# Attention loop of a post-norm layer: query norm moved one unit later and joined with the key norm, states in order, outputs' products in two passes

## The edit

The query's sums of squares are taken one iteration later, together with the sums of the next unit's keys, into one PSUM bank; one clamp, one logarithm and one exponential serve both. The gate's matmuls no longer wait for the clamp. VectorE's order in an iteration becomes: mask, scan, state steps 0 and 1, key decay, state steps 2 and 3, clamp, query decay, output scale. Within a step the addition now stands before the scaling. ScalarE takes the norms' root before the query's square, and GpSimd scales the values before it makes the low part of the query's squares. The outputs' eight products run as four with the scores and then four with the state.

```diff
@@ tensor, gate(u)
-                if u >= 2:
-                    pe.wait_ge(key_ncl, u - 1)
@@ tensor, in place of query_norm(u) and key_norm(u)
+            def norms(u):
+                pe.wait_ge(nrm_cl, u)
+                if u and has_q(u - 1):
+                    pe.wait_ge(qry_lo, qn(u))
+                    for p in range(4):
+                        pe.matmul(ps_n[:, p:p + 1], SQQ.bitcast(BF16)[:, 256 * p + 1:256 * p + 256:2], c_ones[:, 0:1],
+                                  start=True, stop=False, skip_group_check=True)
+                        mm = pe.matmul(ps_n[:, p:p + 1], SQL[:, p * 128:(p + 1) * 128], c_ones[:, 0:1],
+                                       start=False, stop=True, skip_group_check=True)
+                if u < NU:
+                    pe.wait_ge(key_sq, u + 1)
+                    for p in range(unit(u)[3] // 128):
+                        mm = pe.matmul(ps_n[:, 4 + p:5 + p], SQK[:, p * 128:(p + 1) * 128],
+                                       c_ones[:, 0:1], start=True, stop=True, skip_group_check=True)
+                mm.then_inc(nrm_mm)
@@ outs(u)
                 for p in range(4):
                     ps_ = slice(p * 128, (p + 1) * 128)
-                    pe.matmul(ps_o[:, ps_], AM[:, ps_], VS[u % 2][:, ps_], start=True, stop=False)
+                    pe.matmul(ps_o[:, ps_], AM[:, ps_], VS[u % 2][:, ps_], start=(p == 0), stop=False,
+                              skip_group_check=True)
+                for p in range(4):
+                    ps_ = slice(p * 128, (p + 1) * 128)
                     pe.wait_ge(st_dec, 4 * m + p + 1)
-                    mm = pe.matmul(ps_o[:, ps_], QD[m % 2][:, ps_], TS[:, ps_], start=False, stop=True)
+                    mm = pe.matmul(ps_o[:, ps_], QD[m % 2][:, ps_], TS[:, ps_], start=False, stop=True,
+                                   skip_group_check=True)
@@ tensor's loop
                     scores(u)
-                    query_norm(u)
...
                     if has_q(u + 1):
                         query(u + 1)
-                    key_norm(u + 1)
+                if u >= -1:
+                    norms(u + 1)
@@ scalar's loop
-                    if has_q(u):
-                        query_rnorm(u)
...
-                if 0 <= u + 1 < NU:
-                    if has_q(u + 1):
-                        query_square(u + 1)
-                    key_rnorm(u + 1)
+                if u >= -1:
+                    rnorm(u + 1)
+                if 0 <= u + 1 < NU and has_q(u + 1):
+                    query_square(u + 1)
@@ gpsimd's loop
+                    scale_v(u + 1)
                     if has_q(u + 1):
                         low_part(u + 1)
-                    scale_v(u + 1)
@@ vector's loop
                     score_mask(u)
-                    query_clamp(u)
...
                 if u >= 0:
-                    state_sums(u)
+                    for p in range(2):
+                        add_state(u, p)
+                        if has_q(u):
+                            scale_state(u, p)
                 if 0 <= u + 1 < NU:
                     key_decay(u + 1)
-                if 0 <= u + 1 < NU:
-                    if has_q(u + 1):
-                        query_decay(u + 1)
-                    key_clamp(u + 1)
+                if u >= 0 and has_q(u):
+                    for p in range(2, 4):
+                        add_state(u, p)
+                        scale_state(u, p)
+                if u >= -1:
+                    clamp(u + 1)
+                if 0 <= u + 1 < NU and has_q(u + 1):
+                    query_decay(u + 1)
                 if u >= 0 and has_q(u):
                     out_scale(u)
```

More of the change, by code:

```diff
@@ L91, in build_program @@
                                                    sem("key_tr"), sem("key_tt"))
-        key_nmm, key_ncl, key_nln, key_rk, val_rk = (sem("key_nmm"), sem("key_ncl"), sem("key_nln"),
-                                                     sem("key_rk"), sem("val_rk"))
+        val_rk = sem("val_rk")
         qry_mm, qry_sq, qry_lo, qry_dec = sem("qry_mm"), sem("qry_sq"), sem("qry_lo"), sem("qry_dec")
-        qry_nmm, qry_ncl, qry_nln, qry_rn = sem("qry_nmm"), sem("qry_ncl"), sem("qry_nln"), sem("qry_rn")
+        nrm_mm, nrm_cl, nrm_ln, nrm_r = sem("nrm_mm"), sem("nrm_cl"), sem("nrm_ln"), sem("nrm_r")
         sc_mm, sc_mask, kv_mm, st_add, st_dec = (sem("sc_mm"), sem("sc_mask"), sem("kv_mm"),
@@ L136, in build_program @@
         OST = [take16(512), take16(512)]
-        RN = take32(4)
-        RS = take32(4 * 128)
+        RS = [take32(4 * 128), take32(4 * 128)]
         PP = [take32(8).rearrange("p (n k) -> p n k", k=2) for _ in range(3)]
         PX = [take32(4), take32(4)]
-        RK = [take32(4), take32(4)]
-        c_keep = take32(520)
+        NR = [take32(8), take32(8)]
+        c_keep = below[:, 0:1040].bitcast(F32)
         ST = [stg[:, k * 1024:(k + 1) * 1024] for k in range(6)]
@@ L224, in qp, with norm_cols, norms_read @@
             return h * PT + max(r - NTP, 0)
+        def norm_cols(u):
+            return (0 if u and has_q(u - 1) else 4), (4 + unit(u)[3] // 128 if u < NU else 4)
+        def norms_read(u):
+            return u + 1 if u and has_q(u - 1) else u
         def halves(ap):
@@ L382, in low_part @@
                 pool.wait_ge(qry_sq, m + 1)
-                if m:
-                    pool.wait_ge(qry_nmm, m)
+                pool.wait_ge(nrm_mm, norms_read(u))
                 pool.tensor_tensor(SQL, SQQ, SQQ.bitcast(BF16)[:, 1:1024:2],
@@ L404, in scale_v @@
                     pool.wait_ge(v_ev, 2 * NTA)
-                pool.wait_ge(key_rk, u + 1)
+                pool.wait_ge(nrm_r, u + 1)
                 if u >= 2:
@@ L410, in scale_v @@
                 pool.tensor_tensor(VS[u % 2].rearrange("p (t n) -> p t n", n=128)[:, 0:np_, :], v3,
-                                   RK[u % 2][:, 0:np_].unsqueeze(2).broadcast_to([128, np_, 128]),
+                                   NR[u % 2][:, 4:4 + np_].unsqueeze(2).broadcast_to([128, np_, 128]),
                                    ALU.mult).then_inc(val_rk)
@@ L619, in _ @@
             pe.wait_ge(key_tt, NU)
-            pe.wait_ge(key_ncl, NU)
+            pe.wait_ge(nrm_cl, NU + 1)
             pe.wait_ge(qry_sq, NQ)
             pe.wait_ge(qry_dec, NQ)
-            pe.wait_ge(qry_ncl, NQ)
             pe.wait_ge(o_ev, NQ)
@@ L680, in pair_decay @@
                     act.wait_ge(dec_x, u - 1)
-                    act.wait_ge(st_dec, 4 * qn(u - 1))
                 act.activation(PP[u % 3][:, 0:np_, :], f, AF.Exp, bias=0.0, scale=-1.0).then_inc(dec_p)
@@ L686, in key_square @@
                 act.wait_ge(key_mm, u + 1)
-                if u:
-                    act.wait_ge(key_nmm, u)
+                act.wait_ge(nrm_mm, u)
                 act.activation(SQK[:, 0:n], ps_k[:, 0:n], AF.Square, bias=0.0, scale=1.0).then_inc(key_sq)
@@ L693, in query_square @@
                 act.wait_ge(qry_dec, m + 1)
-                if m:
-                    act.wait_ge(qry_nmm, m)
+                act.wait_ge(nrm_mm, norms_read(u))
                 act.activation(SQQ, ps_q[:, 0:512], AF.Square, bias=0.0, scale=1.0).then_inc(qry_sq)
@@ L703, in key_turned, with rnorm @@
                 act.activation(KT[:, 0:n], ps_t[:, 0:n], AF.Copy, bias=0.0, scale=1.0).then_inc(key_tt)
[L706 to L720, removed]
+            def rnorm(u):
+                a, b = norm_cols(u)
+                act.wait_ge(nrm_cl, u + 1)
+                act.activation(NR[u % 2][:, a:b], NR[u % 2][:, a:b], AF.Ln, bias=0.0, scale=1048576.0).then_inc(nrm_ln)
+                act.wait_ge(nrm_ln, u + 1)
+                act.activation(NR[u % 2][:, a:b], NR[u % 2][:, a:b], AF.Exp, bias=cstv[:, 3:4],
+                               scale=-0.5).then_inc(nrm_r)
             def mean_a(i):
@@ L883, in score_mask, with clamp @@
                 v.tensor_tensor(AM, ps_s[:, 0:512], c_tri[:], ALU.mult).then_inc(sc_mask)
[L885 to L894, removed]
+            def clamp(u):
+                a, b = norm_cols(u)
+                v.wait_ge(nrm_mm, u + 1)
@@ L895, in key_clamp @@
                 if u >= 2:
                     v.wait_ge(val_rk, u - 1)
[L897 to L923, removed]
@@ new lines, in clamp, with add_state @@
+                    v.wait_ge(o_ev, qn(u - 2))
+                v.tensor_scalar(NR[u % 2][:, a:b], ps_n[:, a:b], 1e-24, None, ALU.max).then_inc(nrm_cl)
+            def add_state(u, p):
+                s, n = unit(u)[1], unit(u)[3]
+                k = pn(u) + p
+                old = RS[u % 2][:, p * 128:(p + 1) * 128]
+                new = RS[u % 2][:, (p + 1) * 128:(p + 2) * 128] if p + 1 < n // 128 else RS[(u + 1) % 2][:, 0:128]
+                if p == 0:
+                    v.wait_ge(kv_mm, u + 1)
+                    v.wait_ge(dec_x, u + 1)
+                if p + 1 == n // 128:
+                    v.wait_ge(st_dec, 4 * qn(u))
+                if k:
+                    v.wait_ge(st_add, k)
```

(18 more changed lines are left out.)

## The program it belongs to

```python
# attention: per head, a linear recurrence with a decay for each key column
q = l2norm(x @ Wq); k = l2norm(x @ Wk); v = x @ Wv
alpha = sigmoid(x @ Wg)
S = alpha[..., None] * S + k[..., None] * v[None, :]
o = S^T q
x = layernorm(x + o @ Wo)
# feed-forward with rounded activations and ternary weights
w_scale = 1 / max(mean(|w|), 1e-5); w_q = clip(round(w * w_scale), -1, 1) / w_scale
h = gelu(act_quant(rmsnorm(x)) @ w1_q); y = act_quant(rmsnorm(h)) @ w2_q
x = layernorm(x + y)
```

## The kernel as it stood

| | before |
|---|---|
| median of the runs | 1070.42 us |
| the profiled execution's own time | 1073.88 us |
| its span, slowest core (first to last instruction) | 1072.3 us |
| busy in the span: TensorE, VectorE, ScalarE, GpSimd | 81%, 69%, 48%, 14% |
| attention loop, about | 110 to 518 us |
| granted TensorE clock in the 50 us windows of 110 to 510 us | 0.81 to 0.91 |
| granted TensorE clock, 560 us to the end | 0.99 |
| share of 16 DMA engines busy, 110 to 510 us | 0.40 to 0.76 |

### Its profile

The page is one execution under the profiler, slowest core; times in us unless marked ns, Lnnn a source line. Parts: engine busy times, 40 slices in busy tenths (PEclk is TensorE's granted clock), DMA queues, the critical chain, the costliest instruction groups (busy, mean ns, idle before and its releaser), DMA issues.

```text
span 1072.3 us, 17101 instructions; the slowest of 8 cores (1059.6 to 1072.3 us)
## 1 busy us (share of the span) xinstructions
PE 873.4 (81%) x4640; PEld 405.9 (38%) x4692; DVE 735.9 (69%) x1484; ACT 512.6 (48%) x904; POOL 153.6 (14%) x196
## 2 busy tenths in 40 slices
PE   2993877676777776776149899999999999999996
PEld 0441433333334333333014344444444444444442
DVE  0036666676668665666237898888889888888882
ACT  0333757676667565665114444453454345435441
POOL 4000221322133222222010000000000000000000
PEclk9997879898878898889569899999999999999999
DMA  9999757686767556443931334344234434511323
GB/s 131 149 260 314 218 150 177 181 195 160 189 163 185 128 139 120 132 118 83 215 77 40 79 79 80 78 99 96 61 81 99 86 76 96 99 37 43 69 65 93
DMA packets 175405, 132.39 MB, mean 123 GB/s; under 512 B 146256, under 2 KB 153552, under 8 KB 175184
## 3 DMA queue, kind: packets, MB, share of 16 engines
q1 hardware_dynamic: 142032, 116.09, 41.5%
q0 software_dynamic: 33280, 15.21, 12.7%
HBM read 108.72 MB, written 12.58 MB: 113 GB/s over the span
## 4 chain that ended last, share of the span: by engine, by line
PE 59%; issue 12%; DMA 11%; DVE 9%; ACT 5%; POOL 1%; DVEq 1%; SPq 0%; ACTq 0%; POOLq 0%
PE pt L605 21%; PE ps L596 20%; PE ps L461 7%; DMA stg<-w1t 6%; PE ps L586 5%; DMA xT<-xdm 4%; DVE work L922 3%; PE ps L471 3%; ACT stg L734 2%; DVE work L875 1%; PE ps L482 1%; PE ps L536 1%; DMA xT<-od 1%; ACT work L703 1%; DVE work L915 1%
## 5 line engine op out<-in xcount | busy, mean ns | idle before, releaser
L596 PE MATMUL ps<-tern,xT 128*128 128x512 fp8e4 x1024 | 231.5, 385 | 18.2 <-DMA xT<-xT 12.9
L596 PEld LDWEIGHTS ps<-tern,xT 128*128 128x128 bf16 x1024 | 101.2, 99 | 144.2 <-issue 27.5
L461 PE MATMUL ps<-xT,wts 128*128 128x512 bf16 (+1 forms) x310 | 88.8, 440 | 43.4 <-DVE work L897 41.6
L605 PE MATMUL pt<-tern,vt 128*128 128x512 fp8e4 x512 | 111.8, 379 | 0.0
L434 POOL TENSOR_TENSOR work<-work,stg 128x1024 f32<-128x1024 f32 x16 | 38.0, 2374 | 455.3 <-DVE work L1042 455.3
L1060 DVE SCALAR_TENSOR_TENSOR vt<-ps,scp,stg 128x512 f32<-128x512 f32 x128 | 89.7, 740 | 18.3 <-PE ps L596 18.0
L938 DVE TENSOR_REDUCE wmp<-stg 128x1 f32<-128x1024 f32 x35 | 42.5, 1215 | 76.3 <-DMA stg<-w1t 76.3
L447 PE MATMUL ps<-tern,xT 128*128 128x512 bf16 x283 | 65.7, 393 | 20.7 <-DMA xT<-xdm 18.2
L779 ACT ACTIVATE vt<-vt 128x1024 f32<-128x1024 f32 x64 | 66.0, 1053 | 31.6 <-DVE vt L1060 31.4
L1066 DVE TENSOR_REDUCE sct<-vt 128x1 f32<-128x1024 f32 x64 | 77.3, 1211 | 1.2 <-ACT vt L779 1.2
L471 PE MATMUL ps<-xT,wts 128*128 128x512 bf16 (+1 forms) x298 | 74.8, 398 | 2.4 <-issue 1.5
(11 more groups left out here) (128 smaller groups left out, 1370.2 us busy)
## 6 DMA issues: line engine op xcount, KB each, us to landing
stg<-w1t SPq DMA_DIRECT2D x64, 512.0 KB, 8.4
stg<-w2t SPq DMA_DIRECT2D x64, 512.0 KB, 4.2
wts<-xtm SPq DMA_DIRECT2D x16, 512.0 KB, 4.2
xT<-xdm POOLq DMA_DIRECT2D x4, 1024.0 KB, 35.7
od<-work SPq DMA_DIRECT2D x32, 128.0 KB, 4.7
out<-work SPq DMA_DIRECT2D x8, 512.0 KB, 2.9
out<-stg SPq DMA_DIRECT2D x8, 512.0 KB, 3.3
tern<-wv POOLq DMA_DIRECT2D x2, 1024.0 KB, 16.1
```

Of the source, the lines that this page charges most:

```text
L461: mm = pe.matmul(ps_g[:, 0:n], WG[h % 2][:, c * 128:(c + 1) * 128], xres[c][:, t0:t0 + n], start=(c == 0), stop=(c == DC - 1))
L596: mm = pe.matmul(ps[s % 4][:, 0:512], N1T[t % 2][:, c * 128:(c + 1) * 128], tern[:, c * 4096 + s * 512:c * 4096 + (s + 1) * 512], start=(c ...
L605: mm = pe.matmul(ps_z[half], N2F[t % 2][bb][:, c2 % 8 * 128:(c2 % 8 + 1) * 128], tern[:, 32768 + c2 * 1024 + half * 512:32768 + c2 * 1024 ...
```

## Timing with the edit

New time over old: 0.9585, so faster.

The kernel after takes 1027.07 us (median of 4 runs, 1025.72 to 1030.26) against 1071.43 us for the kernel before on the same chip (the median of four runs by now): ratio 0.9585, 95% interval 0.9552 to 0.9617, 44 us less. The forecast was 1052 us with a range of 1038 to 1066: the direction held, the size did not.

A forecast was written before the change was run, and what follows sets the result against it. The prediction took a ring of waits through TensorE, ScalarE and VectorE, no full engine, to bound the attention loop. Freeing the gate from clamp and query decay, 28 us cut to 18 us, gave 1052 us, range 1038 to 1066.

The forecast's parts named there:

- four state steps: VectorE's state updates in the attention loop, counted as one link of the bounding chain; no gain claimed from their order.
- the ring of waits: Attention loop, 40 units in some 400 us: gate, ScalarE, keys, state products, state steps, decays and clamp bound it, no full engine.
- Clamp and query decay leave the ring: Before the next gate on VectorE: 0.75 us a unit no longer waited for, 28 us over 40 units, cut to 18 us.
- ScalarE would end last in half the units: Before the gate's exponential: gain 0.2 us there, 0.6 to 0.7 us where gate matmuls end last; 0.45 x 40 = 18 us.
- and then the gate: After the last state step (497.94): key decay, query decay and clamp until 499.21, then the gate's matmuls.
- The query norm's stall for GpSimd, 3.7 us, small: TensorE's wait at the query norm goes too, 3.7 us, claimed to be small.
- ScalarE's time before the gate's exponential: Root, query square and decays: 2.8 us after a last state step 0.6 us later, 3.4 against 3.6, gain 0.2 us.

## Looking back

### Why the prediction was wrong

**The main cause.** The kernel gained 44 us where 18 us had been forecast. Some 18 to 20 us of it come from a term that the prediction did not have: the order of addition and scaling inside VectorE's four state steps. With everything else of the change in place but the state block left as before, the kernel took 1043.7 us (ratio 0.9733). With the addition put ahead of the scaling, and nothing else, it took 1023.8 us (ratio 0.9566); the kernel after, which has the key decay between the steps as well, took 1027.1 us. The new order put alone into the kernel before made it 1044.5 us (ratio 0.9745), 27 us less by itself. The other 28 us come from the rest of the change. The 1043.7 us of the kernel without the new order lie inside the forecast range of 1038 to 1066 us, but by another sum than the prediction's, as the terms below show; that would have been luck in part.

**Step that failed: "four state steps" taken as a fixed length.** The prediction counted the steps into the ring of waits, the closed chain of steps on TensorE, ScalarE and VectorE that one unit after another has to go through, and never asked how they are spaced. It put the change of their order at nothing, without a reason. Before, a scaling needs the state that the addition right ahead of it has written. It starts 0.45 us after that addition starts, while the addition starts 0.26 us after the scaling, which it does not depend on: 0.71 us a step. With the addition first, the scaling of the same step needs only the state of the step before, and the next addition needs the one two operations back. Every start is 0.26 us after the last (the key decay, where it stands between two steps, aside), 0.52 us a step. Three gaps of 0.2 us in 32 units with queries make 19 us by these rows, and 18 to 20 us were measured. The timeline of the kernel before showed both spacings side by side; the prediction read only the last addition of it.

The Trainium skill, in "VectorE: DVE Perf Modes", section "The DRAIN you can't avoid", says of a semaphore after each of eight copies in a row that it "costs nothing extra here", and its section "Rules for kernel authors" advises for chained operations to save operations and not semaphores. This case's rows, on operations of 0.34 us, differ: the wait for the operation directly ahead costs 0.19 us (0.45 against 0.26 us from start to start), and the same number of operations and semaphores ran 20 us faster in another order. The measurement decides.

**"Clamp and query decay leave the ring": right in direction, and mis-sized.** The prediction had 28 us for freeing the gate from the clamp and the query decay, cut to 18 us because ScalarE would end last in half the units. Freeing the gate alone gave 13 us (1058.9 us), and putting the gate's wait and the clamp's old place behind the query decay back into the kernel after cost 13 us (1040.0 us). Both are below 18 us. What took the rest back was not only ScalarE. (The prediction read "and then the gate" off a unit behind which there is no gate any more; the last gate's matmuls start at 489.26 us. One unit earlier the clamp ends at 489.11 and the gate does follow, so the reading holds there.)

**"The query norm's stall for GpSimd, 3.7 us, small": this step failed too.** That wait was small in the kernel before because TensorE had already waited ahead of the gate. Query decay, query square (0.6 us on ScalarE), low part (1.1 us on GpSimd in the mean) and query norm form a second chain from the same point. With the gate freed alone, TensorE waited 45.7 us for it, 32 times, where it had waited 40.3 us ahead of the gate before. The rest of the change without the order of the steps took the kernel from 1058.9 to 1043.7 us, 15 us. That is the query norm out of this place, the clamp ahead of the query decay, one logarithm and exponential in place of two, the new order on ScalarE and GpSimd, and the outputs' products in two passes. These parts were not separated from each other. In the same step TensorE's busy time fell from 870.3 to 853.7 us, with 12.6 us less in the key's matmuls and 9.1 us less in the outputs' products with the scores, so the clock and the two passes may have a share in the 15 us that no run shows.

**ScalarE's time before the gate's exponential.** The estimate was 2.8 us from the last state step to the last decay in the new order; the trace shows 2.57 us, against 3.6 us before. The prediction added 0.6 us because the key decay would push steps 2 and 3 back. It does push them, but the four steps with the key decay among them last 2.74 us, as long as the four steps without it before (2.73 us), since the gaps are gone. So ScalarE was ready 1.0 us earlier in the ring where 0.2 us had been forecast. In that unit it is still the one that ends last: the gate's matmuls end at 452.37 and the exponential starts at 452.68.

**The sum, as measured.** Gate freed: 13 us. Later query norm and the rest of the change without the order of the steps: 15 us more. Addition ahead of scaling: 18 us more by the ratios (20 us by the medians). Key decay between the steps: +2 us, within the interval of its run. Together 44 us. The parts do not simply add: the order of the steps is worth 27 us in the kernel before and 18 to 20 us in the kernel after.

**What stays open.** Why the order of the steps alone gave 27 us and not 19 us is argued, not shown. In the kernel before, a gate's matmul takes 420 to 459 ns in the mean, over the eight cores. In each of the seven other kernels, whatever it changed, it takes 390 to 410 ns, which is 8 to 10 us less busy time in the loop. So the first change made to the kernel before, the order of the steps as well as the freed gate, gets these 9 us beside its own term, and a second one does not get them again. That fits 19 + 9 us there and 18 to 20 us in the kernel after. If it is so, little of the freed gate's 13 us is left to the wait itself. Why more gates run at the higher clock level is open: with the wait for the clamp put back into the kernel after, TensorE idled 20 us ahead of the gates again and the mean stayed (403 against 404 ns). The outputs' products in two passes were not tried by themselves.

### What to carry to other kernels

Where an engine runs a chain of short operations, read the start-to-start times in the timeline: two different spacings between operations of one length can mean that some of them wait for the one right ahead. An independent operation that is there anyway, put between the dependent ones, takes the gap away. Before a wait is taken out, follow what else starts at the same point: a wait of a few microseconds in the table can be the next one of 45 us. An experiment that swaps two operations has to keep the waits in their old place, or it measures the slipped wait as well. And a change to one engine's chain can move another engine's clock, so look at the mean of one matmul beside the waits, on every core.

### What the runs showed of the hardware

A VectorE operation on 128 x 128 elements that waits for the operation right ahead of it (the scaling behind the addition in the kernel before) starts 0.45 us after that one's start; one that does not depend on it starts after 0.26 us, although each takes 0.34 us. GpSimd's low part of the query's squares took 1.13 us on average before and 1.26 us after with the same shape (L385 and L393 of the two kernels), and TensorE has no recorded wait for it any more. A gate's eight matmuls took 1.89 us in some units and 3.4 to 3.6 us in others of one execution, at the two levels of TensorE's clock. Over the loop the mean of one of them was 420 to 459 ns on the eight cores of the kernel before, with 41 to 45 us of idle time ahead of them, and 399 to 406 ns with the order of the steps alone, with 33 to 37 us.
